# Values of two pairs per product, key logarithms in spare rows, another prologue and another last pair in an attention kernel

### Which function is being tuned?

```python
def attn(xn):                                   # S = 1024, H = 16, DH = 64, RAMP = 32
    q, k, v = (split_heads(xn @ W) for W in (Wq, Wk, Wv))
    w = softmax(q @ k.T / DH + causal)
    mask = clip((arange(S) + span_val * S) / (RAMP + 1), 0, 1)     # by key, for each head
    w = w * mask
    w = w / (sum(w) + 1e-8)
    return join_heads(w @ v) @ Wo

def ffn(xn):
    x_int = clip(round(xn / scale), -127, 127)
    return (x_int * scale) @ (ternary_weight - 1).T + bias

xn = layernorm(x)
return x + attn(xn) + ffn(xn)
```

### What was edited?

The values are made for two neighbouring pairs at once, from the two-part rows and two-part weights that the queries and keys use: in the turn of each pair four of the eight row blocks, each 256 columns wide. The weight splits move from GpSimd to ScalarE, the key masks from VectorE to GpSimd; the key logarithms are held in rows 32 to 47 of `kext`; constant rows are brought in by DMA. The prologue has another order, with products of constants that nothing reads (`idle_products`), six ahead of the first turn and nine between the maxima; the next pair's `Q` and `K` and the first three score tiles come before `V`. The last pair has an order of its own, and there the denominators of the second half take their last four tiles straight from `prob` into a slot of the ring.

```diff
-PE_FIRST = "Q+ K+ M0+ M1+ M2+ M3+ M4+ M5+ M6+ M7+ M8+ M9+ M10+ M11+ V+"
-DVE_FIRST = ("mask1+ Qlo+ mask2+ Klo+ R0+ R1+ R2+ R3+ R4+ R5+ R6+ R7+ R8+ R9+ R10+ R11+ Rc+ mask3+ Vs+ scale+")
-ACT_FIRST = "Qhi+ Khi+ keys+"
+PE_FIRST = ("Q+ K+ M0+ M1+ M2+ I0+ M3+ I1+ M4+ I2+ M5+ I3+ M6+ I4+ M7+ I5+ M8+ I6+ M9+ I7+ M10+ I8+ M11+ Q++ T+ "
+            "K++ S0+ S1+ S2+ V+")
+DVE_FIRST = ("Qlo+ Klo+ R0+ R1+ R2+ R3+ R4+ R5+ R6+ R7+ R8+ R9+ R10+ R11+ Rc+ Tc+ Qlo++ Klo++ keys+ Vs+")
+ACT_FIRST = "xf0+ Qhi+ xf1+ Khi+ rest+ keys+ wv+ Qhi++ Khi++ E0+ E1+ E2+"
+
+PE_LAST = "T G11- S0 S1 S2 D1- S3 S4 S5 Y1- S6 S7 D0 G3 S8 S9 S10 Y0 S11 F1 G7 D1 G11 Y1"
+POOL_LAST = "L0 A0 L1 A1 L2 A2 L3 A3 A4 A5 A6 L8 L9 L10 A7 L11"
...
             for h in range(2):
                 head = (i % NPB) * 2 + h
-                sp.dma_start(kext[p][h * DH + 1:h * DH + 3, :].bitcast(F32),
-                             lnw[head:head + 1, :, :].bitcast(F32)).then_inc(kext_landed[p], 16)
+                for n in range(2):
+                    sp.dma_start(kext[p][h * DH + 1 + n:h * DH + 2 + n, :].bitcast(F32),
+                                 lnw[n][head:head + 1, :].bitcast(F32)).then_inc(kext_landed[p], 16)
...
             def turned(b, c, src):
 
                 cols = slice(c * HALF, (c + 1) * HALF)
-                dve.wait_ge(xf_done, 2 * b + c + 1)
+                dve.wait_ge(x1_done if b == 0 else xf_done, 2 * b + c + 1)
...
-            def weighted_values(i, p):
+            def weighted_values(i):
...
-                if i >= 2:
-                    dve.wait_ge(pv_done, tiles_upto(i - 2, NT - 1))
+                if i >= 4:
+                    dve.wait_ge(pv_done, tiles_upto(i // 2 * 2 - 3, NT - 1))
...
                 for c in range(2):
                     if name == "Q":
-                        pe.wait_ge(x2_done, 2 * (i // NPB) + c + 1)
+                        pe.wait_ge(x1_done, 2 * (i // NPB) + c + 1)
...
             def values(i):
 
                 s = slot("V", i)
-                pe.wait_ge(wv_landed, 16)
-                for kb in range(KB):
-                    last = t_.matmul(ring[:, s, kb // HB, (kb % HB) * P:(kb % HB + 1) * P],
-                                     xf[i // NPB % 2][:, kb * P:(kb + 1) * P], wv[:, (i % NPB) * P:(i % NPB + 1) * P],
-                                     start=True, stop=True)
+                pe.wait_ge(wv_lo_done, 1)
+                pair = i % NPB // 2 * 2
+                cols = slice(pair * P, (pair + 2) * P)
+                xa, xb = x1[i // NPB % 2], x2[i // NPB % 2]
+                for k in range(HB):
+                    kb = i % 2 * HB + k
+                    out = ring[:, s, k // 2, (k % 2) * 2 * P:(k % 2 + 1) * 2 * P]
+                    rows = slice(kb * P, (kb + 1) * P)
+                    t_.matmul(out, xa[:, rows], wv1[:, cols], start=(k % 2 == 0), stop=False)
+                    t_.matmul(out, xa[:, rows], wv2[:, cols], start=False, stop=False)
+                    last = t_.matmul(out, xb[:, rows], wv1[:, cols], start=False, stop=(k % 2 == 1))
                 last.then_inc(v_ready, 1)
...
             def denominators(i, c):
 
+                out = den_bank(i, c)
+                direct = range(NT - HB, NT) if c == 1 and i == LAST else ()
...
+                for t in direct:
+                    lo = first_col(t)
+                    pe.wait_ge(sel_done, i * NDIAG + DIAG_UPTO[t])
+                    for h in range(2):
+                        last = t_.matmul(out[h * DH:(h + 1) * DH, lo:HALF], ones[:, :],
+                                         prob[(i * NT + t) % NPROB][:, h, lo:HALF], start=False, stop=(t == NT - 1))
                 last.then_inc(den_ready, 1)
...
+            def idle_products():
+
+                t_.matmul(pv[:, :], ident[:, :], causal[:, :], start=True, stop=True)
+
             pe.wait_ge(consts_done, NCONST)
+            for n in range(NIDLE):
+                idle_products()
```

More of the change, by code:

```diff
@@ L63, in happens @@
         return i == 1
+    if name == "F1":
+        return i == LAST
+    if name[0] == "I":
+        return i == 0
     if name == "q":
@@ L72, in happens, with walk @@
     return True
-def walk(plan, first=""):
+def walk(plan, first="", last=None):
+    seen = set()
     for i in range(-1, N_PAIRS + 1):
-        for word in (first if i < 0 else plan).split():
+        for word in (first if i < 0 else plan if last is None or i < LAST else last).split():
             name = word.rstrip("+-")
-            pair = i + (1 if word[-1] == "+" else -1 if word[-1] == "-" else 0)
-            if 0 <= pair < N_PAIRS and happens(name, pair):
+            pair = i + word.count("+") - word.count("-")
+            if 0 <= pair < N_PAIRS and happens(name, pair) and (name, pair) not in seen:
+                seen.add((name, pair))
                 yield name, pair
-IN_RING = [("X", -2)] + [u for u in walk(PE_PLAN, PE_FIRST) if u[0][0] in "QKSMV"]
-IN_BESIDE = [u for u in walk(PE_PLAN, PE_FIRST) if u[0][0] in "TDYXW"]
+PE_ORDER = list(walk(PE_PLAN, PE_FIRST, PE_LAST))
+IN_RING = [("X", -2)] + [u for u in PE_ORDER if u[0][0] in "QKSMV" or u == ("D1", LAST)]
+IN_BESIDE = [u for u in PE_ORDER if u[0][0] in "TDYXWF" and u not in (("D1", LAST), ("Y1", LAST))]
 PLACE = {u: n for n, u in enumerate(IN_RING)}
@@ L134, in attention_ffn @@
         x2 = [sb(f"x2_{n}", [P, S], F32R) for n in range(2)]
-        xf = [sb(f"xf{n}", [P, S]) for n in range(2)]
+        xf = sb("xf", [P, S])
         fq = sb("fq", [P, S])
         w_raw = [xn_sb[:, (B - 2 + n) * S:(B - 1 + n) * S] for n in range(2)]
+        wv_raw = xn_sb[:, S:2 * S]
         w1 = [sb(f"w1_{n}", [P, H * DH], F32R) for n in range(2)]
         w2 = [sb(f"w2_{n}", [P, H * DH], F32R) for n in range(2)]
-        wv = sb("wv", [P, H * DH])
+        wv1 = sb("wv1", [P, H * DH], F32R)
+        wv2 = sb("wv2", [P, H * DH], F32R)
         wo = sb("wo", [P, NPB, P])
@@ L151, in attention_ffn @@
         mrow = [sb(f"mrow{p}", [P, S], F32R) for p in range(2)]
-        lnw = sb("lnw", [H, 2, S], F32R)
-        v_sb = [sb(f"v_{p}", [P, KB, 2, DH]) for p in range(2)]
+        HEADS = slice(32, 32 + H)
+        lnw = [kext[n][HEADS, :] for n in range(2)]
+        v_sb = [sb(f"v_{p}", [P, KB, 4, DH]) for p in range(2)]
         NPROB = 8
@@ L253, in attention_ffn @@
         NCONST = 4
+        NEXT = 8
+        NIDLE = 6
         FQ_STEPS = 7
@@ L257, in slot, with den_bank @@
             return PLACE[name, i] % NSLOT
+        def den_bank(i, c):
+            return ring[:, slot("D1", i), 0, :] if ("D1", i) in PLACE and c == 1 else beside[:, :]
         def tiles_upto(i, t):
@@ L280, in _ @@
             sp.wait_ge(w_first_landed, 32)
-            sp.dma_start(wv[:, :], wv_dram[:, :]).then_inc(wv_landed, 16)
             for n, w in enumerate((wq_dram, wk_dram)):
                 sp.dma_start(w_raw[n][:, P:H * DH], w[:, P:H * DH]).then_inc(w_rest_landed, 16)
+            sp.dma_start(wv_raw, wv_dram[:, :]).then_inc(wv_landed, 16)
+            sp.wait_ge(ext_zero, 4)
+            sp.wait_ge(rows_filled, 2)
+            for p in range(2):
+                for h in range(2):
+                    sp.dma_start(kext[p][h * DH:h * DH + 1, :].bitcast(F32),
+                                 minus_one.rearrange("r c n -> r (c n)")).then_inc(ext_done, 16)
+                    sp.dma_start(mrow[p][h * DH:h * DH + 3, :].bitcast(F32),
+                                 plus_one.rearrange("r c n -> r (c n)")).then_inc(ext_done, 16)
             for b in range(1, B):
@@ L340, in _ @@
             pool.wait_ge(consts_done, NCONST)
[L341 to L354, removed]
+            g.memset(minus_one, -1.0).then_inc(rows_filled, 1)
+            g.memset(plus_one, 1.0).then_inc(rows_filled, 1)
+            pool.wait_ge(rows_filled, 2)
+            g.memset(eps16, EPS_SUM).then_inc(pool_step, 1)
+            pool.wait_ge(pool_step, 3)
+            wgt = fq[HEADS, :]
+            g.iota(wgt, [[1, S]], base=0, channel_multiplier=0,
+                   allow_small_or_imprecise_dtypes=True).then_inc(pool_step, 1)
             def rest_of_weights(n, cols, count):
@@ L373, in _ @@
[L373 to L381, removed]
@@ L382, in _ @@
-            pool.wait_ge(pool_step, 7)
-            g.tensor_scalar(lnw[:, 0, :], wgt, 1.0, None, ALU.mult).then_inc(lnw_split, 1)
-            pool.wait_ge(lnw_split, 1)
[L385 to L390, removed]
+            pool.wait_ge(pool_step, 4)
@@ new lines, in _ @@
+            pool.wait_ge(key_step, 1)
+            for h in range(H):
+                g.tensor_scalar(mask[:, :, h], key_no[:, :], span_b[:, h:h + 1], 1.0 / (RAMP + 1),
+                                ALU.add, ALU.mult).then_inc(key_step, 1)
+            pool.wait_ge(w_lo_done, 2)
+            pool.wait_ge(key_step, 1 + H)
+            g.tensor_scalar(wgt, wgt, 0.0, 1.0, ALU.max, ALU.min).then_inc(wgt_done, 1)
+            pool.wait_ge(wgt_done, 1)
+            g.tensor_scalar(mask[:, :, :], mask[:, :, :], 0.0, 1.0, ALU.max, ALU.min).then_inc(key_step, 1)
```

(69 more changed lines are left out.)

135 lines of the change are left out of this document (77 added, 58 removed).

### What did one profiled run look like?

The page is one execution under the profiler, slowest core; times in us unless marked ns, Lnnn a source line. Parts: engine busy times, 40 slices in busy tenths (PEclk is TensorE's granted clock), DMA queues, the critical chain, the costliest instruction groups (busy, mean ns, idle before and its releaser), DMA issues.

```text
span 1025.6 us, 19261 instructions
## 1 busy us (share of the span) xinstructions
PE 989.4 (96%) x7169; PEld 636.0 (62%) x7169; DVE 781.4 (76%) x1753; ACT 452.7 (44%) x600; POOL 735.0 (72%) x646
## 2 busy tenths in 40 slices
PE   3699999999999999999999999999999999999996
PEld 2466666666666666666666666666666666666654
DVE  8778888888788888877768777777877777777752
ACT  2144544444544444544444544444454444454441
POOL 8686766777776677776867676768776667767685
PEclk9599999999999999999999999999999999999998
DMA  6000000000000000000000000000000000000000
GB/s 169 2 2 1 3 2 2 3 2 1 2 22 3 3 2 2 2 3 2 3 12 12 2 3 2 2 2 3 1 2 22 2 2 3 1 2 2 3 1 21
DMA packets 12124, 8.44 MB, mean 8 GB/s; under 512 B 1280, under 2 KB 11520, under 8 KB 12032
## 3 DMA queue, kind: packets, MB, share of 16 engines
q1 hardware_dynamic: 11424, 7.08, 2.5%
q10 hardware_dynamic: 608, 0.14, 0.1%
HBM read 4.33 MB, written 2.10 MB: 6 GB/s over the span
## 4 chain that ended last, share of the span: by engine, by line
PE 92%; DVE 3%; POOL 2%; issue 2%; DMA 1%; ACT 1%; POOLq 0%; SPq 0%; DVEq 0%
PE ring L867 28%; PE pv L884 23%; PE ring L840 10%; PE beside L910 7%; PE ring L827 6%; PE beside L893 6%; PE ring L817 3%; PE ring L818 3%; PE ring L819 3%; POOL psumd L432 1%; DVE rowmax L672 1%; PE beside L906 1%; PE beside L847 1%; DMA x_sb<-in_L_attn_query 0%; POOL psumd L428 0%
## 5 line engine op out<-in xcount | busy, mean ns | idle before, releaser
L488 ACT ACTIVATE prob<-ring 128x1024 f32<-128x1024 f32 (+3 forms) x384 | 297.5, 812 | 350.5 <-PE ring L867 342.3
L432 POOL TENSOR_TENSOR psumd<-psumd,prob 128x1024 f32<-128x1024 f32 (+3 forms) x256 | 429.5, 1678 | 29.2 <-POOL psumd L432 1.3
L668 DVE CUSTOM_DVE_ANT_0 ring<-ring,causal 128x128 f32<-128x128 f32 (+3 forms) x512 | 240.4, 517 | 114.4 <-PE ring L840 114.0
L867 PE MATMUL ring<-q,k 64*128 64x512 f32 (+3 forms) x2304 | 284.7, 353 | 3.6 <-DVE rowmax L672 2.0
L884 PE MATMUL pv<-prob,v 128*64 128x512 f32 (+3 forms) x1536 | 267.0, 490 | 0.0
L407 POOL TENSOR_SCALAR_AFFINE_SELECT prob<-prob 128x256 f32<-128x256 f32 x256 | 104.1, 407 | 198.6 <-ACT prob L488 196.0
L867 PEld LDWEIGHTS ring<-q,k 64*128 64x128 f32 x2304 | 189.8, 186 | 48.8 <-ACT prob L488 10.6
L884 PEld LDWEIGHTS pv<-prob,v 128*64 128x64 f32 x1536 | 104.7, 137 | 154.1 <-issue 141.1
L672 DVE TENSOR_REDUCE rowmax<-ring 128x2 f32<-128x1024 f32 x128 | 153.3, 1219 | 17.4 <-PE ring L840 14.1
L428 POOL TENSOR_TENSOR psumd<-prob 128x768 f32<-128x768 f32 x64 | 134.2, 2097 | 42.4 <-ACT prob L488 37.4
L840 PE MATMUL ring<-k,q 64*128 64x512 f32 (+3 forms) x768 | 143.7, 411 | 6.8 <-ACT k L477 2.4
(11 more groups left out here) (97 smaller groups left out, 865.0 us busy)
## 6 DMA issues: line engine op xcount, KB each, us to landing
x_sb<-in_L_attn_query SPq DMA_DIRECT2D x4, 512.0 KB, 7.1
out<-x_sb SPq DMA_DIRECT2D x8, 256.0 KB, 2.3
kext<-lnw SPq DMA_DIRECT2D x64, 8.0 KB
mrow<-maxrow SPq DMA_DIRECT2D x64, 4.0 KB
wv<-in_L_attn_Wv SPq DMA_DIRECT2D x1, 512.0 KB, 3.5
wo<-in_L_attn_Wo SPq DMA_DIRECT2D x1, 512.0 KB, 7.3
xn_sb<-in_L_attn_Wq SPq DMA_DIRECT2D x1, 448.0 KB, 4.4
xn_sb<-in_L_attn_Wk SPq DMA_DIRECT2D x1, 448.0 KB, 5.1
```

Source lines behind the costliest of these rows:

```text
L432: g.tensor_tensor(acc[:, :, lo:HALF], acc[:, :, lo:HALF], pr[:, :, lo:HALF], ALU.add).then_inc(acc_done, 1)
L488: a.activation(prob[n % NPROB][:, :, lo:HALF], ring[:, slot(f"S{t}", i), :, lo:HALF], ACT.Exp, scale=1.0 / DH).then_inc(exp_done, 1)
L668: last = v.tensor_tensor_reduce(out=ring[:, s, h, 0:n], in0=ring[:, s, h, 0:n], in1=causal[:, HALF - n:HALF], scale=1.0, scalar=MASKED, op ...
L867: last = t_.matmul(ring[:, s, h, lo:HALF], k[p][rows, keys], q[p][rows, cols], start=(at == 0), stop=(at == len(parts) - 1))
```

### What were the times without the change?

| what | before |
|---|---|
| median of three runs | 1027.55 us |
| time of the profiled execution | 1027.36 us |
| its span in the trace | 1025.6 us |
| TensorE busy | 989.4 us (96%) |
| VectorE, ScalarE, GpSimd busy | 781.4, 452.7, 735.0 us |
| TensorE busy between 100 and 500 us | 399.14 us |
| granted TensorE clock, 15 to 20 us | 1.00 |
| granted clock, 25 to 30 and 30 to 40 us | 0.50 and 0.50 |
| granted clock, 40 to 50 us | 0.67 |
| granted clock, 1020 to 1026 us | 0.50 |
| share of TensorE in the chain that ended last | 92% |
| share of L827 (the values) in that chain | 6.4% |

### Did it help?

The kernel now needs 1.0% less time.

| what | before | after |
|---|---|---|
| median of five runs | 1027.39 us | 1018.31 us (1013.19 to 1020.43) |
| ratio, 95% interval | | 0.990 (0.9871 to 0.993) |
| span of the profiled execution | 1025.6 us | 1011.5 us |
| start of the second pair's turn | 72.88 us | 63.81 us |
| from there to the start of the last pair's turn | 913.33 us | 909.96 us |

The kernel became 9.1 us faster by the medians; the forecast was 25 us, and 1018.31 us lies above its range. A turn of the loop begins with the transpose of the maxima (L847 before, L919 after), so the last three lines cut the span in prologue, loop and end: 9.07, 3.37 and 1.66 us of gain, 14.1 us together in the profiled execution. This was the fastest of the five; the others had mean granted clocks of 0.990 to 0.998 where it had 1.00.

What follows compares the result with a forecast made beforehand. The prediction took TensorE to bound the loop. Values 12, prologue 10 and end 3 us sum to 25 us saved, so 1002.5 us, range 995 to 1011 us.

Steps and rivals of the forecast that it cites:

- What bounds the loop: Loop: TensorE, busy 399.14 of 400 us between 100 and 500 us, bounds it, so shortening its work shortens the run.
- The values, 12 us forecast: Loop: twelve products take 1.65 us a pair instead of 2.05, 12.8 us over 32 pairs, of which 12 are kept.
- The prologue, 10 us forecast: Before the loop: row copy follows the maxima at once, first scores start near 36 us instead of 47.80; 10 us counted.
- constant products fill the gaps: Prologue: products of constants fill TensorE's gaps, so the granted clock, 0.50 from 25 to 40 us before, is expected at 1.00.
- The end, 3 us forecast: After the loop: sums through TensorE, feed-forward earlier, no half clock; extra denominator steps take back some 2 us; 3 us counted.
- The strongest way to a slower kernel: Value products: full 128-row weight loads set the pitch, 0.256 us each, 33 us more in all, 1047 us; slower given 0.04.

### Why the prediction came out wrong: VectorE's row of work kept what the values saved

The direction was right: faster was forecast, and the ratio is 0.990. The size was wrong: 25 us were forecast, 14.1 us came in the profiled execution (the fastest of five) and 9.1 us by the medians. The main cause is that some 12 us forecast for the values in the loop did not come, because VectorE's work held TensorE up; the 5 us between the two measures are about what nine constant products in the prologue cost (median 1018.31 us with them, 1013.32 us without).

**What bounds the loop.** The prediction read from TensorE's 399.14 busy us of 400 that all its savings count. This step failed. VectorE is busy only 76% of the span, but its work is uneven: from the fourth maxima unit (R3) over two Newton steps, the weighting of the values and a further maxima unit to the normalisation it has a row with hardly a gap, 5.64 us before and 5.65 us after the change. TensorE's projection needs the end of that row and starts 0.18 us behind it before and 0.14 us behind it after. From the start of the values to the projection TensorE took 6.09 us before and 6.05 us after, although the values take 0.36 us less. In the kernel before, TensorE's own work over the same stretch was as long as the row, so no product waited; the sign that could be read there was that weight loads waited for the weighting in 31 turns, 7.6 us in all. TensorE busy and TensorE alone binding are not the same. The proof is a run of the kernel before: with the weighting moved ahead of a Newton step, so that VectorE idled 0.42 us a turn, the turns grew from 30.00 to 30.40 us and the run took 1037.84 us against 1027.19 us. VectorE's share of the chain that ended last rose from 3% before to 11% after the change.

**The values, 12 us forecast.** The price of the work was right: twelve products take 1.63 us against the estimate of 1.65 us, eight took 2.0. What was wrong is the step that 12 of the 12.8 us estimated for TensorE would be kept. In ordinary turns (the shortest, such as the last six) nearly nothing was: they take 29.96 us against 30.00. The main cause of the small gain is this row of VectorE's work. A third of the value products left out took another 0.48 us a turn off TensorE, and the loop stayed the same (909.82 against 909.96 us). Moving the weighting ahead of the Newton steps on VectorE only moved the wait to the projection (912.45 us). Only when the projection was put one maxima unit later as well, so that TensorE had other work meanwhile, did the loop shorten, to 906.15 us, with both waits gone. That gave 3.8 of some 12 us. The rest is not explained: TensorE's products follow each other a little less closely in that order, and weight loads of its score tiles wait 12.5 us in all for ScalarE, where it was 1.1 us. The Trainium skill, "TensorE: Matmul & The Clock Gate", section "Architectural detail: the array is 16× 32×32, not 1× 128×128", says that VectorE's queue is strictly first in, first out. The trace agrees: the last value product starts at 501.20 us, and the weighting, which needs nothing else, starts at 501.95 us, when the Newton step ahead of it is nearly through.

**What the loop did gain, and was not forecast.** The loop became 3.37 us shorter, 3.16 us of it in three turns, those behind the last pair of a batch. There the first quantisation step of the new batch on VectorE had stood ahead of the seventh and eighth maxima units, and a score tile takes the slot of one of them. In that place it begins beside a GpSimd addition and takes 2.7 to 2.9 us; where the change puts it, behind the normalisation of the first half, GpSimd pauses and it takes 0.74 us. With this step alone put back, the three turns were 32.10, 31.85 and 31.85 us again (30.74 to 31.05 with the move) and the loop 913.39 us, where it was 913.33 us before. The prediction did not speak of this step. The Trainium skill, "SBUF — State Buffer", section "Summary: rules for kernel authors", says that a VectorE operation in its two-port mode and one of GpSimd exclude each other, the later one waiting for the end of the first. The trace agrees with it: begun 0.02 us after an addition of GpSimd that takes some 2.4 us, the step lasts 2.90 us, not far from the 3.1 us of the addition and its own 0.74 us one behind the other. That the step is in the two-port mode is not seen in a trace. The other 27 turns gain 0.21 us together: most are up to 0.16 us shorter, but the third turn is 0.81 us longer (31.09 against 30.28 us), which no run explains.

**The prologue, 10 us forecast.** The mechanism was right: the row copy follows the maxima, and the first score tile starts at 36.95 us, where "near 36 us" was said. In the profiled execution 9.07 us came. But that "constant products fill the gaps" was wrong: they are longer than the gaps. A maxima unit and a constant product take 28.72 to 30.15 us, 1.43 us, at the upper clock and 2.73 us at the lower, where VectorE needs about 1.15 us for a unit (4.61 us for four, in the trace before). So TensorE becomes the slower one of the two in this stage, and the stage hangs on the clock: in six profiled executions with the same constant products the second turn began at 63.81 us where the clock was at 1.00 throughout, at 65.10 to 65.38 us where it was low between 12 and 16 us (0.57 to 0.58), and at 67.97 and 68.42 us where it was low again between 20 and 24 us (0.50), among the maxima. With the nine between the maxima left out it began at 64.29 us and the kernel took 1013.32 us (1011.84 to 1013.83), 5.0 us less than the changed kernel's median of 1018.31 us (1013.19 to 1020.43), at a lower mean clock (0.989 to 0.995 against 0.990 to 1.00). With none of the fifteen it took 1012.98 us. So where the clock held, the nine gained 0.5 us of the stage (63.81 against 64.29 us), and where it did not they cost 0.8 to 4.1 us. The six ahead of the first turn brought nothing that shows: 1013.32 us with them alone, 1012.98 us without. That the clock is the reason for the changed kernel's spread is argued from the granted clocks of its five runs (1.00 for 1011.5 us of span, 0.990 for 1018.7 us) and from the profiled executions, in which the low stretches lie in the prologue. The Trainium skill, "TensorE: Matmul & The Clock Gate", section "What's actually happening", has the moment at which the clock changes vary from run to run of one kernel. The profiled executions with this prologue fit it, with a low stretch at 12 to 16 us (granted clock 0.62) in one and none in another; but TensorE had been idle for 1.71 us ahead of it in the first and for 0.69 us in the other, so they do not show which of the two made the difference.

**The end, 3 us forecast, 1.66 us measured.** The sums through TensorE, with some 2.1 us for the extra denominator products, came as forecast, and the last projection ran at the upper clock (1.16 against 1.92 us). The step that was missed is the new order of the last turn ahead of them: the projection of the pair before stands behind one score tile less, waits 1.17 us for its normalisation where it waited 0.23 us before, and the last score tile then starts 0.93 us later in the turn (20.94 against 20.01 us). This is read from the two traces; the last turn alone was not tried.

**The strongest way to a slower kernel** was that full weight loads set the pitch of the value products. They do not do so at the feared price: one product of 256 columns starts 0.12 us after the other, with a weight load between each two, where 0.256 us would have been needed.

### What carries over to other kernels?

Ahead of counting a saving on the busy engine, follow the second engine over the same stretch: if it goes with hardly a gap from one hand-over to the next, its work is the bound there, however low its share of the span, and the saving turns into a wait. A wait that can be named is not yet the cause; moving the work that ends it may only move the wait. Filler products that are to hold a clock should be checked against the gap at the lower clock too: here they were longer than it (2.73 us for a unit and its filler against 1.15 us), and the kernel was 5 us faster without them.

### What did the runs show of the hardware?

- A product of 128 rows and 256 columns of type fp32r starts 0.12 us after the one before it, with a weight load of 128 columns for each; the fp32 ones of 128 columns take 0.25 us (2.0 us for eight).
- Six constant products from 2.30 us on, back to back for 7.0 to 7.9 us, did not secure the clock for what followed: it stood at 1.00 through the query and key products where TensorE was idle for 0.69 us after them, and fell to 0.50 within these products in the profiled runs where it was idle for 1.4 to 2.1 us. With no constant products and TensorE idle until 11.39 us, these products began at the pace of the lower level (0.43 us apart) and were at the upper (0.23 us) from 16.25 us on.
- The clock column of the profile can read 1.00 where products have the lower level's pace: 0.63 us for 512 columns at 13.8 to 15.5 us without constant products, and at 15.7 to 20 us in the kernel before.
- The same VectorE step (128 x 1024 fp32, two scalar operations) took 0.74 us in a pause of GpSimd and 2.90 us when it began 0.02 us after a GpSimd addition of 128 x 1024; begun 0.21 us after one, it took 2.73 us.
- At a granted clock of 0.50, between 20 and 28 us, the maxima stage of the prologue took no more time than VectorE needs for it, as long as no constant products stood in it.
